# Score matmuls of the full-attention and causal layers on 32-row tiles, heads innermost

**Profiler page.** The page is one execution under the profiler, slowest core; times in us unless marked ns, Lnnn a source line. Parts: engine busy times, 40 slices in busy tenths (PEclk is TensorE's granted clock), DMA queues, the critical chain, the costliest instruction groups (busy, mean ns, idle before and its releaser), DMA issues. The chain is left out here.

```text
span 1770.0 us, 28625 instructions
## 1 busy us (share of the span) xinstructions
PE 1654.1 (93%) x9666; PEld 1017.9 (58%) x9666; DVE 1098.7 (62%) x2686; ACT 1071.9 (61%) x1918; POOL 43.5 (2%) x45
## 2 busy tenths in 40 slices
PE   3798999999999999999949989999999999999997
PEld 2344445456885554568834434545678665545686
DVE  6673876883447787853237569677634578687242
ACT  1364557776557767876315545687764577777742
POOL 0000000000000000000000000010000000000000
PEclk8898989999999999999979899899999999999999
DMA  5000000000000000000000000000000000000000
GB/s 138 12 1 1 1 1 1 1 1 1 1 1 1 1 1 1 1 1 1 7 20 1 1 1 1 1 1 1 1 1 1 1 1 1 1 1 1 1 7 7
DMA packets 15036, 10.10 MB, mean 6 GB/s; under 512 B 6304, under 2 KB 12720, under 8 KB 14896
## 3 DMA queue, kind: packets, MB, share of 16 engines
q1 hardware_dynamic: 14672, 8.22, 1.7%
q0 software_dynamic: 224, 0.00, 0.0%
HBM read 7.17 MB, written 1.05 MB: 5 GB/s over the span
## 5 line engine op out<-in xcount | busy, mean ns | idle before, releaser
L1101 DVE TENSOR_REDUCE nmax<-ps 128x1 f32<-128x512 f32 (+3 forms) x1024 | 559.0, 585 | 117.3 <-PE ps L824 109.9
L947 ACT ACTIVATE wide<-ps 128x512 f32<-128x512 f32 (+3 forms) x1024 | 487.7, 522 | 206.1 <-PE ps L842 197.6
L824 PE MATMUL ps<-k_ops,q_lat 128*128 128x512 f32 (+7 forms) x640 | 266.4, 420 | 3.5 <-ACT wide L947 2.2
L842 PE MATMUL ps<-q_lat,k_ops 128*128 128x512 f32 (+3 forms) x640 | 253.5, 410 | 1.3 <-ACT wide L947 1.3
L998 ACT ACTIVATE wide<-ps,be_sb 128x512 f32<-128x512 f32 x256 | 167.5, 693 | 141.6 <-PE ps L888 138.4
L895 PE MATMUL ps<-we_sb,wide 128*128 128x128 f32 x2048 | 241.3, 276 | 3.7 <-ACT wide L998 1.6
L895 PEld LDWEIGHTS ps<-we_sb,wide 128*128 128x128 f32 x2048 | 235.3, 192 | 16.1 <-ACT wide L998 13.9
L854 PE MATMUL ps<-wide,va 128*16 128x512 f32 (+3 forms) x2048 | 230.7, 525 | 6.3 <-ACT wide L947 5.4
L1215 DVE SCALAR_TENSOR_TENSOR ctxs<-ps,gates,ctxs 128x128 f32<-128x128 f32 x256 | 72.0, 344 | 216.8 <-PE ps L895 216.8
L938 ACT ACTIVATE part<-ps,cst 128x512 fp32r<-128x512 f32 x160 | 109.7, 687 | 110.4 <-PE ps L781 108.3
L824 PE MATMUL ps<-k_ops,q_x 128*128 128x512 f32 (+3 forms) x384 | 164.8, 430 | 2.1 <-ACT wide L947 1.1
(11 more groups left out here) (182 smaller groups left out, 1833.6 us busy)
## 6 DMA issues: line engine op xcount, KB each, us to landing
wide<-L_ffn_We_dram SPq DMA_DIRECT2D x1, 2048.0 KB, 10.5
xs<-L_attn_a_x_dram SPq DMA_DIRECT2D x4, 256.0 KB, 3.4
out_dram<-xs SPq DMA_DIRECT2D x4, 256.0 KB, 2.3
cst<-const_dram SPq DMA_DIRECT2D x1, 691.0 KB, 4.2
wide<-L_attn_a_c_attn_w_dram SPq DMA_DIRECT2D x1, 192.0 KB, 4.2
wide<-L_attn_b_w_qkv_dram SPq DMA_DIRECT2D x1, 192.0 KB, 4.3
rows<-L_ffn_ln_g_dram SPq DMA_DIRECT2D x2, 64.0 KB
rows<-L_ffn_ln_b_dram SPq DMA_DIRECT2D x2, 64.0 KB
```

The costliest lines, as they stand in the source:

```text
L824: pe.matmul(bank[:, 0:n], q[:, qt * P:(qt + 1) * P], k[:, 0:n], start=(kind == "ffn"), stop=True, skip_group_check=True)\
L842: pe.matmul(bank[:, lo:T], k[:, kt * P:(kt + 1) * P], q[:, lo:T], start=(kind == "ffn"), stop=True, skip_group_check=True)\
L947: act.activation(wide[:, slot, j, lo:T], bank_of(*name)[:, lo:T], ACT.Exp, scale=scale).then_inc(st_done, 1)
L1101: dve.tensor_reduce(nmax[:, s, j, qt:qt + 1], bank_of(*name)[:, 0:n], AX.X, ALU.max, negate=True).then_inc(sm_done, 1)
```

**Old kernel.**

- median of 3 runs: 1777.95 us (1777.11 to 1780.3)
- span of the profiled execution: 1770.0 us
- TensorE matmul (PE) busy: 1654.1 us (93%), 9666 matmuls
- TensorE weight load (PEld) busy: 1017.9 us (58%)
- VectorE (DVE) busy: 1098.7 us (62%)
- ScalarE (ACT) busy: 1071.9 us (61%)

**Computes.**

```python
x = x + attn_a(layernorm(x))     # causal, scores over 32 latent features a head
x = x + ffn(layernorm(x))        # full attention, then experts
x = x + attn_b(layernorm(x))     # causal, 8 features a head
x = x + ffn(layernorm(x))

# attn_b
scores = einsum('bhsk,bhtk->bhst', Q, K) / sqrt(d_k)
probs = softmax(where(causal, scores, -inf))
attn = einsum('bhst,bhtk->bhsk', probs, V)
# ffn
scores = einsum('bhqd,bhkd->bhqk', q, k) / sqrt(HD)
ctx = einsum('bhqk,bhkd->bhqd', softmax(scores), v)
out1 = layernorm(x + ctx @ Wo + bo)
top_g, top_i = top_k(softmax(out1 @ Wr), 2)
for e in range(8):
    acc += (gelu(out1 @ We1[e] + be1[e]) @ We2[e] + be2[e]) * gate_e
return layernorm(out1 + acc)
```

**Modification.** In full-attention and causal layers a head's score matmul uses its own 32 partitions of the query tile and of the key tile. The padded key copies, their ScalarE task and their zeroing are gone; the key tile is written directly and is double-buffered. For the maxima the loop over heads is innermost. In the causal layer the mask is added by four matmuls with 32 rows of contraction each. Three constant tables of 512 columns are loaded and turned to bf16. The planner has other durations and other priorities. The latent layer's matmuls stay.

```diff
-LEAD, GRAIN, SWITCH = 47976, 100, 0
-SOON = {...}
+LEAD, GRAIN, SWITCH = 20310, 1, 0
+SOON = {...}
...
+    for name, m in (("ident", eye), ("mask_qk", mask_qk), ("mask_kq", mask_kq)):
+        put(name + "_rows", np.tile(m.reshape(4, 32, P).transpose(1, 0, 2).reshape(32, 4 * P), (4, 1)))
...
+def max_order(kind):
+
+    if kind == "latent":
+        return [(j, qt) for j in range(GH) for qt in range(QT)]
+    return [(j, qt) for qt in range(QT) for j in range(GH)]
...
         def span(n):
-            return PASS * n // QT + (106 if kind != "ffn" else 0)
+            if kind == "latent":
+                return PASS * n // QT + 106
+            return 40 + TILE * n // QT + (90 if kind == "causal" else 0)
...
-                for j in range(GH):
-                    add("act", ("spread", s, L, g, j), SPREAD, ("dve", ("pk", s, L, g)), used,
-                        ("act", ("spread", s, L, g, j - 1)) if j else None)
...
-                add("pe", name, 4 * PASS * w // QT + 60, ("act", ("v", *here)), ("act", ("st", s, L, g, kt, GH - 1)), prev)
+                add("pe", name, 4 * PASS * w // QT + 200, ("act", ("v", *here)), ("act", ("st", s, L, g, kt, GH - 1)), prev)
...
+def after_end(task):
+
+    eng, name = task
+    tiled = eng == "pe" and name[0] in ("max", "st") and LAYERS[name[2]] != "latent"
+    return LATENCY[eng] + (TAIL if tiled else 0)
...
-        q_x = sb("q_x", [P, 2, T], F32R)
-        k_ops = sb("k_ops", [P, 2, 2, GH, T], F32R)
+        q_x = sb("q_x", [P, 2, 2, T], F32R)
+        k_x = sb("k_x", [P, 2, 2, T], F32R)
+        k_ops = sb("k_ops", [P, 2, GH, T], F32R)
...
                             q, k = queries(s, L, g, j), keys(s, L, g, j)
-                            if kind == "latent":
-                                q, k = q[0:96], k[0:96]
+                            lo, hi = (0, 96) if kind == "latent" else (32 * j, 32 * j + 32)
+                            q, k = q[lo:hi], k[lo:hi]
                             bank = open_bank(*name)
                             n = T if kind == "ffn" else (qt + 1) * P
-                            if kind != "ffn":
+                            if kind == "latent":
                                 pe.matmul(bank[:, n - P:n], ident_bf[:], mask_bf[:, 0, :], start=True,
                                           stop=False, skip_group_check=True)
+                            elif kind == "causal":
+                                for i in range(4):
+                                    pe.matmul(bank[:, n - P + 32 * i:n], rows_bf[lo:hi, 0, i, :],
+                                              rows_bf[lo:hi, 1, i, 32 * i:P], start=(i == 0), stop=False,
+                                              skip_group_check=True)
...
-                            if kind != "ffn":
+                            if kind == "latent":
                                 pe.matmul(bank[:, lo:lo + P], ident_bf[:], mask_bf[:, 1, :], start=True,
                                           stop=False, skip_group_check=True)
+                            else:
+                                q, k = q[32 * j:32 * j + 32], k[32 * j:32 * j + 32]
+                            if kind == "causal":
+                                for i in reversed(range(4)):
+                                    pe.matmul(bank[:, lo:lo + 32 * i + 32], rows_bf[32 * j:32 * j + 32, 0, i, :],
+                                              rows_bf[32 * j:32 * j + 32, 2, i, 0:32 * i + 32], start=(i == 3),
+                                              stop=False, skip_group_check=True)
...
-                        elif what == "spread":
...
-                            act.copy(keys(s, L, g, j)[lo:hi], k_all[lo:hi, s, :].bitcast(F32)).then_inc(spread, 1)
```

More of the change, by code:

```diff
@@ L42 @@
 M_ROW_LAT = 96
-LEAD, GRAIN, SWITCH = 47976, 100, 0
-SOON = {"apply": -88373, "av": 10395, "be2": -17408, "bias": 63213, "cT": 77115, "end": 9923,
[4 rows of a table removed]
+LEAD, GRAIN, SWITCH = 20310, 1, 0
+SOON = {"apply": 890994, "av": -450121, "be2": -959898, "bias": 1205561, "cT": 426917, "end": 97144,
[5 rows of a table added]
 def constants():
@@ L68, in constants @@
     put("ident", eye)
-    put("mask_qk", np.where(i[None, :] > i[:, None], np.float32(NEG), np.float32(0)))
-    put("mask_kq", np.where(i[:, None] > i[None, :], np.float32(NEG), np.float32(0)))
+    mask_qk = np.where(i[None, :] > i[:, None], np.float32(NEG), np.float32(0))
+    mask_kq = np.where(i[:, None] > i[None, :], np.float32(NEG), np.float32(0))
+    put("mask_qk", mask_qk)
+    put("mask_kq", mask_kq)
+    for name, m in (("ident", eye), ("mask_qk", mask_qk), ("mask_kq", mask_kq)):
+        put(name + "_rows", np.tile(m.reshape(4, 32, P).transpose(1, 0, 2).reshape(32, 4 * P), (4, 1)))
     exponent = np.arange(0, LAT, 2, dtype=np.float32) / np.float32(LAT)
@@ L101 @@
 CONST, CONST_AT = constants()
-PASS, TURN, ROWS = 216, 430, 880
+PASS, TILE, TURN, ROWS = 216, 70, 430, 880
 LATENCY = {"pe": 198, "dve": 200, "act": 200, "pool": 80}
-SPREAD = 520
+TAIL = 150
 TABLE = 1300
+def max_order(kind):
+    if kind == "latent":
+        return [(j, qt) for j in range(GH) for qt in range(QT)]
+    return [(j, qt) for qt in range(QT) for j in range(GH)]
 def sequence_tasks(s):
@@ L135, in sequence_tasks @@
             if kind != "latent":
-                for n, free in (("pq", used), ("pk", ("act", ("spread", s, L, g - 1, GH - 1)) if g else None)):
+                for n in ("pq", "pk"):
                     name = (n, s, L, g)
@@ L139, in sequence_tasks @@
                     add("act", name, 575, ("pe", name))
-                    add("dve", name, 663, ("act", name), free)
-                for j in range(GH):
-                    add("act", ("spread", s, L, g, j), SPREAD, ("dve", ("pk", s, L, g)), used,
-                        ("act", ("spread", s, L, g, j - 1)) if j else None)
+                    add("dve", name, 663, ("act", name), used)
             else:
@@ L156, in sequence_tasks @@
                         add("dve", two, 663, ("act", two), used)
[L157 to L168, removed]
+            order = None
+            for j, qt in max_order(kind):
+                n = QT if kind == "ffn" else qt + 1
+                name = ("max", s, L, g, j, qt)
+                made = [("m2q", s, L, g, j), ("m2k", s, L, g, j)] if kind == "latent" else \
+                    [("pq", s, L, g), ("pk", s, L, g)]
+                add("pe", name, span(n), *(("dve", x) for x in made), order)
+                add("dve", name, 65 + 133 * n, ("pe", name), ("dve", ("fold", s, L, g - 1)) if g else None,
+                    ("dve", order[1]) if order else None)
+                order = ("pe", name)
             fold, up = ("fold", s, L, g), ("mT", s, L, g)
@@ L196, in sequence_tasks @@
             add("dve", ("wo", *here), 1330 if kind == "latent" else 602, ("pe", ("wo", *here)))
-            if kind == "latent" and s == 1:
-                add("pool", ("zero", *here), 3500, ("pe", ("cT", *here)))
             add("dve", ("end", *here), 0, ("dve", ("wo", *here)))
@@ L242 @@
                "stats": ("dve", ("norm", "wo", "sum")), "applied": ("dve", ("apply",)),
-               "folds": ("dve", ("fold",)), "shifts": ("act", ("lift",)), "spreads": ("act", ("spread",)),
+               "folds": ("dve", ("fold",)), "shifts": ("act", ("lift",)),
                "zs": ("dve", ("z",)), "z_highs": ("act", ("split",)), "z_lows": ("dve", ("split",)),
@@ L256, in __init__ @@
         tasks["dve", ("norm", 1, 0)] = (ns, before + [("dve", ("oT", 0, 0, NG - 1))])
-        tasks["act", ("spread", 1, 1, 0, 0)][1].append(("pool", ("zero", 1, 0)))
         reader = {"misc": "dve", "scores": "act", "smax": "dve"}
@@ L272, in __init__ @@
             k = stack.pop()
-            rank[k] = tasks[k][0] + max((rank[a] + LATENCY[k[0]] for a in after[k]), default=0)
+            rank[k] = tasks[k][0] + max((rank[a] + after_end(k) for a in after[k]), default=0)
             for x in tasks[k][1]:
@@ L292, in __init__ @@
                 what = name[0]
-                start = max([clock[eng]] + [end[x] + LATENCY[x[0]] for x in tasks[k][1]])
+                start = max([clock[eng]] + [end[x] + after_end(x) for x in tasks[k][1]])
                 ring = next((r for r, members in self.RINGS.items() if what in members), None)
@@ L400, in hybrid_kernel @@
         mask_bf = sb("mask_bf", [P, 2, P], BF16)
+        rows_bf = sb("rows_bf", [P, 3, 4, P], BF16)
         small = sb("small", [P, 128])
@@ L434, in hybrid_kernel @@
         m_rows = sb("m_rows", [P, T])
-        k_all = sb("k_all", [P, 2, T], F32R)
         part = sb("part", [P, 2, T], F32R)
@@ L542, in _ @@
                 step(dve.memset(mx_lat[:].bitcast(F32), 0.0))
-                step(dve.memset(k_ops[:, 0].bitcast(F32), 0.0))
                 dve.wait_ge(loaded, n_loads[loaded])
@@ L548, in _ @@
                 step(dve.tensor_copy(mask_bf[:, 1, :], c("mask_kq")))
+                for n, name in enumerate(("ident_rows", "mask_qk_rows", "mask_kq_rows")):
```

(34 more changed lines are left out.)

**Outcome.** The edit cost 13.0% of the run time.

The changed kernel takes 2006.97 us (median of 5 runs, 1984.81 to 2014.57) against 1777.95 us; the ratio is 1.1296, 95% interval 1.1233 to 1.136. It is slower by 13%; I had forecast 1713 us, faster. The profiled execution is the fastest of the five (span 1983.2 us, clock 0.848); the clock of the others was 0.83 to 0.84.

What follows compares the result with a forecast made beforehand. TensorE was taken as the bound: 113 us less in full attention, 20 more in the causal layer and 20 more for waits gave 73 us, 65 counted because of VectorE's maxima; forecast 1713 us, range 1645 to 1775.

Steps and rivals of the forecast that it cites:

- TensorE's time to issue the work: Attention stretches: what counts for the kernel's time, since the two sequences of a pass fill each other's waits.
- TensorE bounds the kernel: Attention stretch at full clock: TensorE busy in 58.93 of 60 us, against 47.36 for VectorE and 41.38 for ScalarE.
- the next limit: Attention stretches: VectorE, a fifth below TensorE; its maxima keep 684 ns each, so of 73 us won 65 count.
- Four heads on four row groups overlap: Full-attention layers, 1024 score matmuls: columns overlap, loads set the pace, 0.14 instead of 0.25 us each, 113 us less.
- Waits where 32-row and 128-row work alternate: On TensorE, where matmuls of the two heights alternate: waits adding another 20 us.
- the net of 73 us: TensorE's expected gain: 113 us less in full attention, 20 more in the causal layer, 20 more for waits; 65 counted.
- The causal layer: 20 us more: 512 score matmuls: three more mask matmuls each cost 0.15 us, against 0.11 won by overlap; 20 us more.
- ScalarE loses 117.8 us of copies: Key copies on ScalarE vanish: off the path, but in the way of exponentials and of evictions that free banks.
- The strongest way to the other side: Row groups' loads don't overlap: causal scores 0.58 instead of 0.29 us, 150 us more, 50 won elsewhere; about 1850; slower 0.16.

**Why the prediction was wrong.**

**Main cause.** The 32-row score and mask matmuls cost TensorE its clock. The changed kernel ran at a mean granted clock of 0.848, the one before at 0.964; with the same order of instructions and the score and mask matmuls over all 128 rows (without padded keys, so that the output is another one) it took 1756.65 us at 0.971, where the changed kernel took 2006.97 us. Counted at full clock the change had made the work shorter, from 1770.0 x 0.964 = 1706 us to 1983.2 x 0.848 = 1682 us. As an estimate: had the clock stayed at 0.964, 1682 us would be 1682 / 0.964 = 1745 us; the span was 1983. By that the clock is worth 239 us, the change without it some 25 us of gain. The 239 us are an upper bound, because this counts all time as if it went with TensorE's clock, and some half-clock stretches were paced by VectorE.

**The step that failed.** The prediction took the attention stretches at full clock ("busy in 58.93 of 60 us of an attention stretch at full clock") and then counted only "TensorE's time to issue the work". The clock after the change was a term that it put at nothing, without a reason. The 1.00 that it read held for a kernel that pads every score of these layers to 128 rows; with 32 rows the clock of the whole span was 0.848. The padding, which looked like waste, kept the clock.

**What holds the clock.** Shown: it is not the order (32-row matmuls in the old order: 2017.25 us, clock 0.851), and not mainly the changes of tile shape (128-row matmuls with two changes added at each full-attention score: 2027.77 us, but 0.962; 32-row matmuls with 564 instead of 1250 changes: 0.863). It is the rows: in the same two 60-us windows of the first full-attention layer the clock was 0.80 and 0.83 at 32 rows, 0.86 and 0.93 at 64, 0.97 and 1.00 at 128, and with the causal layer alone back at 128 rows it was 1.00 there and 0.69 still in the next full-attention layer. PE's busy share says nothing of this: it was 93% at a clock of 0.964, 94% at 0.971 and at 0.848, 96% at 0.790. Rows are not everything, though: with a 128-row matmul of zeros put before each 32-row one the clock was 0.790 over the span, when each of the two stood alone for 0.3 to 0.4 us. Why rows matter, and what else does, is open; nor was it tried whether a matmul of zeros alone counts. Rows of zeros beside rows with data did no harm: three of four rows of the padded keys are zeros in the kernel before, which stood at 1.00 in both windows.

**Step by step.**

- "TensorE bounds the kernel": right over the whole. VectorE, named as the next limit, was met in places: from 330 to 335 us it was busy for all 5.00 us, with a maximum every 0.6 us. Over the span it was not: its idle time ahead of the 512-column maxima grew from 70.5 to 157.0 us.
- "Four heads on four row groups overlap", priced at 113 us: right where four heads follow each other (four matmuls of 512 columns in 0.51 us). But the other sequence's scores and other tasks come between them, and two score matmuls of one row group start 0.34 us apart, later than two 128-row ones (0.23). So the 113 us are probably too high; no run measures this term by itself.
- "Waits where 32-row and 128-row work alternate: 20 us": mis-sized at full clock. A change of shape costs about 0.12 us, and there are 1250 instead of 680 of them: as an estimate 570 x 0.12 = 68 us. With 68 for 20 the net of 73 us becomes 25, and the runs show 1704 - 1682 = 22 us at full clock, against 128 rows in the same order (13 to 36 with the spread of the changed kernel's runs). That the two are so close is partly luck, since the terms beside this one are off or unmeasured.
- "The causal layer: 20 us more": not seen at full clock. With this layer back at 128 rows the kernel took 1891.5 x 0.894 = 1691 us at full clock, against 1668 to 1691 us with it at 32 rows. The 0.05 us for each added mask matmul stands in no row, and no run shows it. The layer lost by its clock: putting it back won 114 of the 250 us.
- "ScalarE loses 117.8 us of copies": true, off the path, and worth little: without them and in the new order, at 128 rows, the kernel was 21 us faster than the one before at the same clock (0.971 and 0.970; at full clock 1704 against 1723 us). How much of it is the copies and how much the order was not separated.
- The strongest way to the other side, with a chance of 0.16 for slower, was weight loads of the masks that do not overlap, priced at about 1850 us (its own terms, 1778 + 150 - 50, give 1878). The side was right, the mechanism wrong: the loads of the score matmuls stretched only from 195 to 231 ns in the mean and those of the masks from 98 to 115 ns, half clock included, and at full clock the causal layer shows no loss.

The Trainium skill, "TensorE: Matmul & The Clock Gate", section "What's actually happening", says that the monitor sets the clock by how busy the PE has been recently. Taken as the busy share of the profile, this case doesn't agree: 94% busy at 0.848 and at 0.971. Whether another measure of busy would agree can't be told from these runs.

**What to carry to other kernels.**

Before you split a full-height matmul into 32-row tiles, price the clock: where scores are mixed with other tasks, fewer rows at a time can halve the clock of everything beside them (here 0.50 through a whole 60-us window), and PE's busy share will not show it; multiply span by granted clock in both traces and compare those first. By the steps of this case row tiles should pay when all four groups are issued together and equal shapes stay together, but no run here was faster with them; each change of shape cost 0.12 us here, and two tiles of one row group in a row were slower than two full ones. A padded operand may be worth its copies because it keeps the clock. The 128-row run in the new order was 21 us faster than the kernel before, but it left the copies out and so gives another output; the new order with the padding kept, which would be the kernel to use, was not run.

**What the runs showed of the hardware.**

- The granted clock was 0.97 in one kernel and 0.80 in the other in a stretch (300 to 360 us) in which PE was busy for 58.39 and 57.45 of 60 us; in this layer only the rows of the score matmuls differed (128, 32).
- At full clock a change of tile shape stretches the step between two matmuls of 512 columns from 0.23 to 0.32 us (128 to 32 rows) and to 0.43 us (32 to 128 rows). With 1024 tiny 32-row matmuls added between 128-row ones, a change cost 0.12 us in the mean.
- Four 32-row matmuls in four row groups start within 0.02 us (0.51 us for all, 0.50 for one); in one row group the step is 0.34 us.
- A page can show PE busy for 5.00 of 5 us while VectorE sets the pace (330 to 335 us: 10 matmuls started, VectorE busy for 5.00 us, clock 0.50).
